# Attention scores and values in two 64-row tiles, with the sums over keys turned round

**Profile.** One profiled execution on the slowest core, in us unless ns is written; L12 is line 12 of the kernel. 1 busy time (PEld: TensorE's weight loads), 2 busy tenths in 40 slices (PEclk: granted clock), 3 DMA queues, 4 the chain that ended last, 5 costly groups with the idle time before them and its releaser, 6 DMA issues. The chain is left out here.

```text
span 349.4 us, 7727 instructions
## 1 busy us (share of the span) xinstructions
PE 316.8 (91%) x2846; PEld 245.2 (70%) x2846; DVE 289.7 (83%) x818; ACT 205.6 (59%) x338; POOL 112.2 (32%) x165
## 2 busy tenths in 40 slices
PE   7899999999998999789899989797999999998735
PEld 5787888777776787467577767566776778676324
DVE  4435899999999747549799999899999859988993
ACT  4067703186484864686666644647748968693523
POOL 5211002533352842233341243026444442361100
PEclk9999999999999999899999999999999999999978
DMA  8999200000000000000000000000000000000001
GB/s 286 428 412 369 92 2 0 0 4 2 0 0 4 2 2 2 0 2 3 31 2 2 30 3 2 30 2 1 3 2 0 2 2 3 5 28 32 30 3 60
DMA packets 5461, 16.43 MB, mean 47 GB/s; under 512 B 512, under 2 KB 2736, under 8 KB 5040
## 3 DMA queue, kind: packets, MB, share of 16 engines
q1 hardware_dynamic: 5200, 15.80, 11.6%
q10 hardware_dynamic: 224, 0.15, 0.1%
HBM read 13.84 MB, written 2.10 MB: 46 GB/s over the span
## 5 line engine op out<-in xcount | busy, mean ns | idle before, releaser
L923 DVE SCALAR_TENSOR_TENSOR o<-v,taps,o 128x192 f32<-128x192 f32 (+14 forms) x240 | 71.0, 365 | 0.0
L397 POOL TENSOR_SCALAR ve<-mv 128x2 f32<-128x2 f32 x32 | 8.6, 269 | 136.1 <-DVE mv L821 135.9
L406 POOL TENSOR_TENSOR h<-h,by_row_sb 128x512 f32<-128x512 f32 x16 | 26.1, 1631 | 22.6 <-DVE z L829 22.6
L424 POOL TENSOR_SCALAR att_blocks<-att,by_part_sb 128x512 f32<-128x512 f32 x32 | 22.5, 721 | 28.7 <-issue 18.5
L589 PE MATMUL banks<-zT,attn_sb 128*128 128x256 f32 x128 | 31.2, 387 | 0.0
L829 DVE TENSOR_SCALAR z<-h,mv,rstd 128x256 f32<-128x256 f32 x64 | 27.1, 464 | 4.7 <-POOL rstd L400 4.1
L589 PE MATMUL banks<-zT,mixer_sb 128*128 128x256 f32 x128 | 30.6, 385 | 0.0
L415 POOL TENSOR_SCALAR q_blocks<-qT,by_part_sb 128x512 f32<-128x512 f32 x32 | 24.7, 791 | 15.9 <-ACT qT L511 15.7
L436 ACT ACTIVATE zT<-banks 128x512 f32<-128x512 f32 x24 | 14.4, 600 | 24.0 <-PE banks L647 23.5
L489 ACT ACTIVATE hid<-banks,by_part_sb 128x256 f32<-128x256 f32 x64 | 25.2, 483 | 5.2 <-PE banks L673 5.1
L589 PEld LDWEIGHTS banks<-zT,attn_sb 128*128 128x128 f32 x128 | 23.5, 190 | 4.5 <-issue 0.8
(11 more groups left out here) (152 smaller groups left out, 716.6 us busy)
## 6 DMA issues: line engine op xcount, KB each, us to landing
gated<-in_x SPq DMA_DIRECT2D x4, 768.0 KB, 7.9
xT<-in_x SPq DMA_DIRECT2D x3, 768.0 KB, 8.5
q_blocks<-in_w_gate_up SPq DMA_DIRECT2D x1, 2048.0 KB, 14.5
out<-h SPq DMA_DIRECT2D x8, 256.0 KB, 2.1
att_blocks<-in_w_down SPq DMA_DIRECT2D x1, 1024.0 KB, 16.5
attn_sb<-in_attn SPq DMA_DIRECT2D x1, 1024.0 KB, 10.6
wp_sb<-in_w_patch SPq DMA_DIRECT2D x3, 256.0 KB, 3.7
xT<-in_x SPq DMA_DIRECT2D x3, 256.0 KB, 4.3
```

The lines of the kernel that those rows point to most:

```text
L406: pool.tensor_tensor(h[g][:, :, :], h[g][:, :, :], bias[:, None, :].to_broadcast([P, TT, HID]), ALU.add).then_inc(biased[n], 1)
L424: ins = pool.tensor_scalar(att_blocks[:, :, g, :], att[b][:, :, :], image_sb[:, g:g + 1], 1.0, ALU.mult, ALU.mult)
L923: link(vec.scalar_tensor_tensor(dst[:, :, lag:], src[:, :, 0:SEQ - lag], tap, dst[:, :, lag:], ALU.mult, ALU.add))
```

**Timings so far.**

- median of 3 runs: 351.6 us (351.21 to 352.28)
- profiled execution: 351.17 us, its span 349.4 us
- TensorE (PE) busy: 316.8 us, 91%; weight loads (PEld) 245.2 us
- VectorE (DVE) busy: 289.7 us, 83%
- ScalarE (ACT) busy: 205.6 us, 59%
- GpSimd (POOL) busy: 112.2 us, 32%
- 60 to 120 us: PE busy 57.03 us, DVE 58.04 us
- 240 to 300 us: PE busy 59.03 us, DVE 54.10 us
- 300 to 350 us: PE busy 36.46 us, DVE 39.49 us

**Task.**

```python
s = einsum('bhtd,bhsd->bhts', q, k)
s = s - s.mean(-1)
mad = abs(s).mean(-1) + 1e-6
s = s / mad * score_gain
r = maximum(where(causal, s, -1000), 0) ** 4
att = r / (r.sum(-1) + 1e-6)
y = einsum('bhts,bhsd->bhtd', att, v)
```

**Modification.** The masked copies go from eight to four. A copy now keeps, by `half_of`, two heads (or images) at once, one in each half of the 128 partitions, and each half is a matmul of its own on 64 rows, into a bank of its own; the row tiles `r` therefore have separate banks, and scores, spread and values take two banks each. The order of heads within the result changes with it.

The sums have the image indicator, padded to 32 columns, as the stationary operand and stream 128 data columns, each of four products into a column tile of its own. The mean of absolute values is squared twice on ScalarE (`madq`); VectorE keeps the sum and the reciprocal, both on 128 x 128 elements. The spread is a product of a 0/1 matrix with the reciprocals. The input chunks get four buffers of their own, the raw ternary weights lie elsewhere and land under two semaphores, and the lists of steps and bank numbers of all engines are written anew.

```diff
-BY_PART = {"b_qk": 2 * CT, "decay": CT, "gain": 1, "image_of": IPT, "causal": SEQ, "identity": P, "b1": FF}
+BY_PART = {"b_qk": 2 * CT, "decay": CT, "gain": 1, "image_of": QUAD, "spread_to": TT * P, "half_of": GROUP, "causal": SEQ, "identity": P, "b1": FF}
...
 # ScalarE, qa (GpSimd's qp and the pair aa, ap alike)
-                    for g in range(HPC // 2):
-                        ins = act.activation(q_blocks[:, :, g, :], qT[b][:, :, :], ACT.Copy, scale=image_sb[:, g:g + 1])
+                    for g in range(GROUP // 2):
+                        ins = act.activation(q_blocks[:, :, g, :], qT[b][:, :, :], ACT.Copy, scale=half_sb[:, g:g + 1])
...
+                elif op == "madq":
+                    mad = den[b][:, 0, :]
...
+                    act.activation(mad, banks.at("sumsa", c)[:, 0:P], ACT.Square, scale=1.0 / SEQ, bias=mad_eps[:, :]).then_inc(mad_step, 1)
+                    act.wait_ge(mad_step, c + 1)
+                    act.activation(mad, mad, ACT.Square).then_inc(mad_done, 1)
...
 # TensorE, scores (the values alike)
-                                    ins = pe.matmul(banks.at(op, c)[32 * j:32 * j + 32, t * HID + ct * P:t * HID + (ct + 1) * P],
-                                                    k_par[e][b][:, ct, t * P + 32 * j:t * P + 32 * j + 32],
-                                                    q_blocks[:, ct, :, image * SEQ:(image + 1) * SEQ],
-                                                    start=(e == 0), stop=(e == 1))
+                                    for r in range(HALVES):
+                                        rows = slice(r * P // 2, (r + 1) * P // 2)
+                                        first = (t * CT + ct) * GROUP * SEQ
+                                        ins = pe.matmul(banks.at(op, c, r)[32 * j:32 * j + 32, first:first + GROUP * SEQ],
+                                                        k_par[e][b][rows, ct, t * P + 32 * j:t * P + 32 * j + 32],
+                                                        q_blocks[rows, ct, :, image * SEQ:(image + 1) * SEQ],
+                                                        start=(e == 0), stop=(e == 1))
...
 # TensorE, sums
-                            ins = pe.matmul(banks.at("sumsa", c)[:, n * IPT:(n + 1) * IPT], src[:, t, ct * P:(ct + 1) * P],
-                                            image_sb[:, :], start=True, stop=True)
+                    for n in range(HALVES * TT):
+                        ins = pe.matmul(banks.at("sumsa", c)[QUAD * n:QUAD * (n + 1), first:first + P], image_sb[:, :],
+                                        src[:, n // TT, n % TT * P:(n % TT + 1) * P], start=True, stop=True)
...
 # TensorE, spread
-                        ins = pe.transpose(banks.at(op, c)[:, n * P:(n + 1) * P],
-                                           s_abs[b][:, n // CT, (n % CT) * P:(n % CT + 1) * P], id_sb[:, :])
+                            ins = pe.matmul(banks.at(op, c, r)[:, t * P:(t + 1) * P], spread_sb[rows, t * P:(t + 1) * P],
+                                            den[b][rows, 1, :], start=True, stop=True)
...
 # VectorE, den
-                    link(vec.tensor_scalar(mad, psum[:, 0:w], 1.0 / SEQ, ATT_EPS, ALU.mult, ALU.add))
-                    settled()
-                    link(vec.tensor_tensor(sq, mad, mad, ALU.mult))
-                    settled()
-                    link(vec.tensor_tensor(sq, sq, sq, ALU.mult))
-                    settled()
...
-                    link(vec.reciprocal(inv, total))
-                    settled()
-                    vec.tensor_copy(s_abs[b][:, :, :].rearrange("p t (a s) -> p (t a) s", s=SEQ),
-                                    inv[:, :, None].to_broadcast([P, w, SEQ])).then_inc(inv_ready, 1)
+                    vec.reciprocal(total, total).then_inc(inv_ready, 1)
```

More of the change, by code:

```diff
@@ L29 @@
 HPC = P // HD
+GROUP = HPC // 2
+HALVES = 2
+QUAD = 32
 CONV = ("conva", "convb", "convc", "convd")
@@ L57 @@
[L57 to L71, removed]
@@ new lines @@
+    turn2.0:1 u2b.1 turn0.4:2 k.0:5 v2.1:4 q.0:1 turn1.2:6 vv.0:2 u1.2:5 v.4:1 scores.0:45 turn2.1:6 ffa.2:12
+    sumsa.0:6 k.1:4 ffb.2:12 sumsb.0 q.1:5 u2.2:4 vv.1:1 spread.0:56 u2b.2 scores.1:12 wo.3:5 v2.2:6 av.0:12
+    sumsa.1:4 u.4:5 proj.0:1 turn1.3:2 sumsb.1 turn2.2:6 u1.3:5 k.2:2 spread.1:56 q.2:1 wo.4:4 turn3.0:2 vv.2:1
+    g0.0:56 g1.0:24 g2.0:15 turn1.4:2 g3.0:64 av.1:12 ffa.3:56 proj.1:4 ffb.3:12 u2.3:5 u1.4:6 scores.2:12
+    t4a.0:4 u2b.3 t4b.0:6 sumsa.2:4 v2.3:5 turn3.1:1 da.0:2 g0.1:61 db.0 sumsb.2 g1.1:52 turn2.3:6 g2.1:15 k.3:6
@@ new lines @@
+    g3.1:41 q.3:7 spread.2:56 turn0.5:2 vv.3:4 scores.3:56 av.2:12 v.5:7 t4a.1:4 proj.2:1 t4b.1:2 u.5:5 ffa.4:67
+    da.1:4 ffb.4:12 db.1 sumsa.3:5 u2.4:6 sumsb.3 u2b.4 turn3.2:7 v2.4:1 g0.2:26 g1.2:75 g2.2:12 spread.3:67
+    wo.5:1 turn2.4:2 g3.2:46 k.4:7 av.3:23 q.4:4 turn0.6:1 vv.4:7 turn1.5:6 v.6:2 u1.5:3 u.6:4 ffa.5:56
+    scores.4:12 t4a.2:3 proj.3:7 u2.5:4 t4b.2:5 sumsa.4:6 da.2:3 db.2 ffb.5:12 sumsb.4 wo.6:5 u2b.5 spread.4:12
+    v2.5:3 turn0.7:0 v.7:6 u.7:4 turn1.6:5 turn2.5:0 u1.6:3 k.5:7 ffa.6:45 q.5:6 av.4:01 ffb.6:23 u2.6:7 vv.5:4
@@ new lines @@
+    u2b.6 scores.5:56 v2.6:2 turn3.3:3 wo.7:0 g0.3:14 sumsa.5:7 g1.3:56 sumsb.5 g2.3:32 turn2.6:0 g3.3:14
+    turn1.7:5 proj.4:3 u1.7:0 k.6:7 ffa.7:56 spread.5:12 ffb.7:34 q.6:0 u2.7:7 vv.6:5 u2b.7 av.5:34 v2.7:6
+    scores.6:12 turn3.4:0 proj.5:7 g0.4:53 turn2.7:4 g1.4:60 sumsa.6:1 g2.4:27 sumsb.6 k.7:5 g3.4:43 q.7:6
+    spread.6:45 vv.7:2 turn3.5:1 t4a.3:3 scores.7:45 t4b.3:6 av.6:01 sumsa.7:2 g0.5:73 proj.6:6 g1.5:01 sumsb.7
+    g2.5:45 t4a.4:7 da.3:3 t4b.4:0 db.3 spread.7:67 g3.5:42 da.4:1 db.4 av.7:56 turn3.6:0 proj.7:3 g0.6:74
@@ L78 @@
[L78 to L82, removed]
@@ L139, in __init__, with place @@
                     uses[b] += 1
-                    outs[b] += op not in ("ffa", "ffb")
                     last[b] = op, c
+                if op not in ("ffa", "ffb"):
+                    for b in map(int, taken[:1] if op in ("scores", "av", "spread") else taken):
+                        outs[b] += 1
     def at(self, op, c, k=0):
         return self.psum[:, self.use[op, c][k][0], :]
+    def place(self, use, bank):
+        return [u[0] for u in self.use[use]].index(bank)
     def both(self, op, c):
@@ L207, in vit_tower @@
             first += n
-        bqk_sb, decay_sb, gain_sb, image_sb, causal_sb, id_sb, b1_sb = (part[n] for n in BY_PART)
+        bqk_sb, decay_sb, gain_sb, image_sb, spread_sb, half_sb, causal_sb, id_sb, b1_sb = (part[n] for n in BY_PART)
         wg_q = sb("wg_q", [P, CT, DFF], BF16)
@@ L258, in vit_tower @@
         v_par = [[sb(f"v{e}{i}", [P, TT, HID]) for i in range(2)] for e in ("even", "odd")]
-        q_blocks = sb("q_blocks", [P, CT, HPC, CHUNK])
-        att_blocks = sb("att_blocks", [P, TT, IPT, HID])
+        q_blocks = sb("q_blocks", [P, CT, GROUP, CHUNK])
+        att_blocks = sb("att_blocks", [P, GROUP, TT * HID])
         s_abs = [sb(f"s_abs{i}", [P, TT, HID]) for i in range(2)]
         att = [sb(f"att{i}", [P, TT, HID]) for i in range(2)]
-        den = [sb(f"den{i}", [P, 4, TT * CT * IPT]) for i in range(2)]
+        den = [sb(f"den{i}", [P, 2, P]) for i in range(2)]
+        mad_eps = sb("mad_eps", [P, 1])
         yT = sb("yT", [P, CT, CHUNK])
@@ L267, in vit_tower @@
         gated = [sb(f"gated{i}", [P, TT, DFF]) for i in range(2)]
-        xT = [sb(f"xT{i}", [P, PK, CHUNK])[:, :, :] for i in range(2)]
-        xT += [flat2(gated[i][:, :, :])[:, 0:PK * CHUNK].rearrange("p (k t) -> p k t", t=CHUNK) for i in range(2)]
+        xT = [sb(f"xT{i}", [P, PK, CHUNK])[:, :, :] for i in range(XT_BUFS)]
         gated_qT = [sb(f"gated_qT{i}", [P, TT, FF, P], BF16) for i in range(2)]
         raw = {
-            "gate": q_blocks[:, 0, :, :].rearrange("p a b -> p (a b)"),
-            "up": q_blocks[:, 1, :, :].rearrange("p a b -> p (a b)"),
-            "down": att_blocks[:, 0, :, :].rearrange("p a b -> p (a b)"),
+            "gate": q_blocks[:, :, :, :].rearrange("p a b c -> p (a b c)"),
+            "up": flat2(gated[0][:, :, :]),
+            "down": flat2(att_blocks[:, :, :]),
         }
@@ L292, in vit_tower @@
         attn_landed = sem("attn_landed")
-        raw_landed = sem("raw_landed")
+        gate_landed = sem("gate_landed")
+        up_landed = sem("up_landed")
         down_landed = sem("down_landed")
@@ L325, in vit_tower @@
         inv_ready = sem("inv_ready")
+        summed = sem("summed")
+        mad_step = sem("mad_step")
+        mad_done = sem("mad_done")
         att_lower = sem("att_lower")
@@ L412, in _ @@
                     if c:
-                        pool.wait_ge(*banks.full("scores", c - 1))
-                    for g in range(HPC // 2, HPC):
-                        ins = pool.tensor_scalar(q_blocks[:, :, g, :], qT[b][:, :, :], image_sb[:, g:g + 1], 1.0,
+                        for r in range(HALVES):
+                            pool.wait_ge(*banks.full("scores", c - 1, r))
```

(134 more changed lines are left out.)

93 lines of the change are left out of this document (53 added, 40 removed).

**Outcome.** Run time went down by 3.1%.

After the change the kernel takes 339.93 us (median of four runs, 339.39 to 343.3), against 351.46 us for the kernel before on the same chip: a ratio of 0.9688, with a 95% interval from 0.9623 to 0.9754, 11.5 us less. In what follows a ratio leaves disturbed executions out while a median may hold some, so where the two differ the ratio is followed; by its ratio the kernel after takes 340.5 us.

The account below looks back on a forecast made before the run. The prediction took TensorE and VectorE to share the limit. TensorE would lose 1.8 us in each of eight chunks, 14 us in all, of which VectorE lets 9 count: 343 us, range 334 to 352 us, faster 0.76.

Parts of the forecast that it names:

- The freed copies count for little: ScalarE loses four 718 ns copies a chunk, GpSimd as much; neither limits, but waits ahead of scores and values shrink 1.4 us each.
- VectorE saves 0.3 us a chunk: VectorE drops a 441 ns copy and small steps, but its 353 ns reciprocal grows fourfold in elements: 0.3 us a chunk saved.
- Two sums save 1.0 us a chunk on TensorE: Attention sums on TensorE: loading 32 indicator columns instead of 128 takes each from 0.85 to 0.35 us.
- the spread, forecast at 0.55 us: Spread of the reciprocals on TensorE: four transposes in 0.51 us become eight 64-row passes in 0.55 us, no change.
- Scores and values save 0.4 us each: TensorE, per chunk: 64 passes in 1.96 us become 128 of half the columns; overlapping row tiles save 0.4 us each.
- The strongest way to the other side, a fixed 30 ns for each pass: Scores and values double on TensorE, 3.8 us more per chunk against 1.0 saved, ending near 362 us; slower given 0.16.
- 9 of TensorE's 14 us reach the end: TensorE loses 1.8 us a chunk, 14 us in all; VectorE holds back part, so 9 count, ending near 343 us.

**Why the prediction was right in its time and wrong in where it comes from.**

The prediction said 343 us, between 334 and 352; the kernel took 339.93 us, against 351.46 before. The main cause is that the masked copies ahead of scores and values were halved, above all those on GpSimd. With as many extra copies as the change took away put back on GpSimd alone, and behind the signal that starts scores and values, the kernel took 349.6 us, 9 to 10 us of the 11.5; with ScalarE's alone it took 344.2 us. The second cause is the turned sums: with sums, reciprocals and spread put back alone it took 346.6 us by the median and 344.8 by the ratio. These prices do not simply add up: with all the old work in the new lists the kernel took 356.0 us, 4.4 us more than the kernel before, so that up to that much of a price may be a list that no longer fits. How it divides was not tried.

- **The freed copies count for little: failed.** The step was that neither ScalarE nor GpSimd is the limit, at 59% and 32% busy, so that only a shorter wait of 1.4 us ahead of scores and values counts, and that in the last chunks. The wait had no price that the times show: extra copies behind the signal cost as much as ahead of it (349.9 and 350.0 us). The load counted, for GpSimd's copies hold up VectorE, which is busy 83%: 794 equal instructions took 280.0 us without the extra copies, 279.8 us with ScalarE's and 286.9 us with GpSimd's too, the lengthening lies in 46 of them that run beside a copy on GpSimd there and not after (8.3 us together), and VectorE's wait for GpSimd's deviations rose from 4.0 to 6.7 us. Together 9.6 us, close to the 9 to 10 us; that each of them lay on the path was not followed, and part of the price goes with a lower granted clock (at 0.984 in both, 347.1 against 340.3 us). The Trainium skill, "SBUF — State Buffer", section "Who interferes with whom", says that VectorE and GpSimd share a pair of ports as an exclusive lock. A VectorE operation on two elements a row that takes 667 to 670 ns where it begins beside a copy on GpSimd, and 219 to 224 ns elsewhere, agrees with that, and so does ScalarE's load, which left VectorE's time unchanged.
- **VectorE saves 0.3 us a chunk: too small.** The reciprocal, on four times the elements, grew from 353 to 953 ns. But VectorE's busy time fell by 9.7 us, 1.2 us a chunk. Its own work is the smaller part: with sums, reciprocals and spread put back alone VectorE was busy 284.9 us in place of 280.0, 0.6 us a chunk; the extra copies on ScalarE and GpSimd put back added 6.9 us. So the term that was to hold TensorE's gain back was itself a gain.
- **Two sums save 1.0 us a chunk on TensorE: held.** A sum fell from 0.81 to 0.91 us to 0.36 us, 9.1 us of busy time in all; the spread, forecast at 0.55 us, takes 0.65. How much of it reaches the end lies between half and nearly all: the old sums, reciprocals and spread put back cost 4.3 to 6.7 us, and some 11 us of such passes added alone took the kernel to 350 us, 9.6 us more.
- **Scores and values save 0.4 us each: right in size, worth nothing.** They fell from 1.89 to 1.42 us, 0.47 us. Yet with the old 128-row passes on the four copies, so that only the amount of TensorE's work is that of before, the kernel took 336.7 us, 3.2 us less; where the copies were doubled, the old passes cost no more than 1.5 us. The row tiles double the instructions of these steps, and in the trace after TensorE stops inside groups for nothing that the profile shows, 2.11 us between the third and the fourth of four transposes, 5.4 us in all; behind the longest stop eight passes took 3.38 us in place of 1.99, with the granted clock at seven tenths in that slice. With the 128-row passes on four copies none of these stops is there. Their cause is open: with more copies on ScalarE alone, and the same passes, they came to 0.3 us. The worth of the row tiles here is that they make four copies enough.
- **The strongest way to the other side, a fixed 30 ns for each pass: did not happen.** 128 passes take 1.42 us where nothing stops them, 11 ns each, where 64 took 1.89 us. The Trainium skill, "TensorEngine Tiling (Array Packing)", section "Instruction Overhead", puts some 60 cycles on each matmul and says that the factor should not be taken from a dimension that is already small. Here a pass in eight tiles costs 11 ns, some 27 cycles at 2.4 GHz, so no such amount is seen per pass.
- **9 of TensorE's 14 us reach the end: the total near, for another reason.** The steps on TensorE lost 16.2 us, its whole busy time 10.9 us, the end 11.5 us. That the total came near is in part luck: the likeness of the last two hid that TensorE's shorter scores and values paid nothing and fewer copies on GpSimd paid most.

**What to carry to other kernels.**

An engine at a third of its time can still set the pace through a neighbour: compare the mean time of the neighbour's unchanged, small operations before and after, and price the load with copies that nobody waits for. A tiling that halves the passes' columns but doubles their number must be priced with the code that it brings; look for stops inside groups that wait for nothing in the profile, and for the clock behind them. Put back every part alone before a total that fits is taken for a confirmed sum.

**What the runs showed of the hardware that was not expected.**

GpSimd's copies of about 0.7 us lengthen some of VectorE's instructions beside them: 22 us more of copies on GpSimd, with as many on ScalarE, came with 6.9 us more of VectorE's time, and one operation of 0.22 us took 0.67 us. TensorE ran 128 short passes with their 128 weight loads in 1.42 us; 16 KB packets of code went from 23 to 31, and stops of 0.4 to 2.1 us appeared in the middle of groups. That the packets came too late is one reading; it was not tried, and with more copies on ScalarE alone the same 31 packets came with 0.3 us of such stops.
